# Attention loop of a transformer stack: steps reordered, window by GpSimd selects in the first attention

**Profiler page.** One profiled execution on the slowest core, in us unless ns is written; L12 is line 12 of the kernel. 1 busy time (PEld: TensorE's weight loads), 2 busy tenths in 40 slices (PEclk: granted clock), 3 DMA queues, 4 the chain that ended last, 5 costly groups with the idle time before them and its releaser, 6 DMA issues. The chain is left out here.

```text
span 2042.1 us, 40835 instructions
## 1 busy us (share of the span) xinstructions
PE 1818.8 (89%) x16076; PEld 1319.7 (65%) x16076; DVE 1502.2 (74%) x3131; ACT 1148.0 (56%) x1942; POOL 207.6 (10%) x175
## 2 busy tenths in 40 slices
PE   7959358996799999999999999988988798699997
PEld 6844145665377777766767777755665466588886
DVE  6987887667777777777777777687766777688885
ACT  3535753556366666666666665535552555377774
POOL 0001400000000000000000000000000100156664
PEclk9979779998999999999999999999998999799999
DMA  6120001002100000000000000010001001778885
GB/s 223 47 79 1 0 0 53 2 3 94 42 22 22 22 22 22 22 22 22 22 22 22 22 1 1 1 52 2 3 21 56 1 3 49 211 235 240 249 254 117
DMA packets 85037, 117.54 MB, mean 58 GB/s; under 512 B 11760, under 2 KB 70576, under 8 KB 84720
## 3 DMA queue, kind: packets, MB, share of 16 engines
q1 hardware_dynamic: 76016, 102.82, 15.6%
q0 software_dynamic: 8832, 12.11, 2.9%
HBM read 99.95 MB, written 14.96 MB: 56 GB/s over the span
## 5 line engine op out<-in xcount | busy, mean ns | idle before, releaser
L2637 PE MATMUL sl_ps_eo<-sl_w,sl_hT 128*128 128x256 f16 x3072 | 353.1, 273 | 0.8 <-DVE sl_hT L2880 0.7
L2614 PE MATMUL sl_ps_h<-sl_slot_inT,sl_w 128*128 128x512 f16 x1536 | 338.1, 379 | 0.5 <-ACT sl_h L2757 0.5
L2637 PEld LDWEIGHTS sl_ps_eo<-sl_w,sl_hT 128*128 128x128 f16 x3072 | 298.2, 98 | 36.1 <-DVE sl_hT L2880 1.3
L2757 ACT ACTIVATE sl_h<-sl_ps_h,sl_b1T 128x512 f32<-128x512 f32 x256 | 175.7, 687 | 170.1 <-PE sl_ps_h L2614 163.1
L2614 PEld LDWEIGHTS sl_ps_h<-sl_slot_inT,sl_w 128*128 128x128 f16 x1536 | 149.7, 98 | 176.2 <-ACT sl_h L2757 2.4
L2880 DVE TENSOR_TENSOR sl_hT<-sl_h,sl_hT 128x512 f16<-128x512 f32 x256 | 176.8, 692 | 102.2 <-ACT sl_hT L2760 97.8
L1149 DVE TENSOR_REDUCE at_neg_max<-at_ps 128x8 bf16<-128x1024 f32 x96 | 116.9, 1221 | 69.0 <-PE at_ps L831 69.0
L2143 PE MATMUL mo_ps_h<-mo_xgT,mo_w 128*128 128x256 f16 x1104 | 125.6, 274 | 5.4 <-issue 4.2
L2894 DVE SCALAR_TENSOR_TENSOR sl_result<-sl_ps_eo,sl_b 128x256 f32<-128x256 f32 x128 | 54.3, 424 | 97.7 <-PE sl_ps_eo L2637 93.4
L1224 POOL MEMSET at_v<- 128x2048 f32 x6 | 10.7, 1817 | 1123.1 <-POOLq L85 1123.1
L2154 PE MATMUL mo_ps_eo<-mo_w,mo_hT 128*128 128x256 f16 x1104 | 124.3, 273 | 0.6 <-DVE mo_y L2395 0.6
(11 more groups left out here) (441 smaller groups left out, 3674.9 us busy)
## 6 DMA issues: line engine op xcount, KB each, us to landing
mo_w_raw<-in_L_ffn_W SPq DMA_DIRECT2D x46, 1024.0 KB, 8.7
sl_w_in<-in_L_ffn_w SPq DMA_DIRECT2D x16, 1024.0 KB, 5.5
at_ctxT<-ctx_pairs SPq DMA_DIRECT2D x9, 512.0 KB, 7.3
mo_b<-in_L_ffn_b SPq DMA_DIRECT2D x23, 128.0 KB, 4.2
ac_attention_w<-L_attention_w SPq DMA_DIRECT2D x3, 768.0 KB, 12.4
w_pairs<-ac_w_pair SPq DMA_DIRECT2D x3, 768.0 KB, 3.2
ac_ctx_all<-in_ctx SPq DMA_DIRECT2D x4, 512.0 KB, 8.2
ctx_pairs<-ac_ctx_pair SPq DMA_DIRECT2D x4, 512.0 KB, 2.6
```

The lines of the kernel that those rows point to most:

```text
L2614: last = pe.matmul(ps_h[:, j % 2], w1[:, e % 2, w, k, j * P:(j + 1) * P], slot_inT[:, q % 2, x, k].rearrange("p b s -> p (b s)"), start=(k ...
L2637: last = pe.matmul(ps_eo[:, b % 2, 0:D], hT[:, hp, j, b * P:(b + 1) * P], w2[:, e % 2, w, j], start=(j, a) == (0, 0), stop=(j, a) == (HJ - ...
L2757: act.activation(h[:, j % 2], ps_h[:, j % 2], ACT.Gelu, bias=b1T[:, q // G4, j:j + 1], scale=1.0 / W_SCALE).then_inc(h_ready, 1)
```

**Old kernel.**

| what | value |
|---|---|
| median of three runs | 2043.6 us |
| the profiled execution, its time and its span | 2044.04 us, 2042.1 us |
| busy share of the span: TensorE, VectorE, ScalarE, GpSimd | 89%, 74%, 56%, 10% |
| one turn, windowed layer: scores (L851) start at 420.93 and 426.94 us | 6.01 us |
| one turn, rotary layer: scores start at 1670.26 and 1675.33 us | 5.07 us |
| normalising: reciprocal (L1155), product (L1158), mean | 0.253 us, 0.425 us |
| a maxima reduction (L1149) at 1671.18 us, until VectorE's next start at 1672.31 us | 1.13 us |
| bias addition on VectorE (L1102), mean | 0.415 us |
| output projection (L895), four matmul records | 1.03 us |

**Task.**

```python
x = x + _L1_xattn_ref(_layernorm(x, axis=-1), ctx_1024, ctx_1024, ...)   # windowed

def _L1_xattn_ref(query, key, value, Wq, bq, Wk, bk, Wv, bv, Wo, bo):
    WINDOW = 64
    Q = (query @ Wq.T + bq).reshape(b, s, N_HEADS, HEAD_DIM).transpose(0, 2, 1, 3)
    K = (key @ Wk.T + bk).reshape(b, s, N_HEADS, HEAD_DIM).transpose(0, 2, 1, 3)
    V = (value @ Wv.T + bv).reshape(b, s, N_HEADS, HEAD_DIM).transpose(0, 2, 1, 3)
    scores = jnp.einsum('bhqd,bhkd->bhqk', Q, K) * scale
    mask = _window_mask(s, WINDOW)            # |query - key| <= 64
    scores = jnp.where(mask[None, None], scores, jnp.float32(-jnp.inf))
    attn = jax.nn.softmax(scores, axis=-1)
    out = jnp.einsum('bhqk,bhkd->bhqd', attn, V)
    return out.transpose(0, 2, 1, 3).reshape(b, s, D_MODEL) @ Wo.T + bo
```

**Change tried.** TensorE's turn is reordered, with further batches between the steps: weighing the values, maxima, transposition of the attended values, of the sums, of the maxima, output projection, scores, shift. The transposed maxima lie in columns of bank 6 that nothing reads, `neg_max` has two buffers, and the maxima of batch 1 use banks 6, 7, 0 and 1. The bias additions move from VectorE to GpSimd. In the windowed layer the f32 scores no longer get the window; GpSimd sets the weights outside it to zero after the exponentials, with four `affine_select` a batch.

```diff
-        neg_max = t.sb("neg_max", [P, R, 32], BF16)
+        neg_max = t.sb("neg_max", [P, 2, R, 32], BF16)
...
-        ps_max = ps_a[:, 0, 0:P // 2].bitcast(BF16)
+        ps_max = ps[:, 6].bitcast(BF16).rearrange("p (k i) -> p k i", i=2 * 32)[:, :, 2 * UNREAD:2 * UNREAD + P // H]
...
-        def max_banks(n):
-            return 2 * (n + 1) % RING
+        def max_bank(n, r):
+
+            return (6, 7, 0, 1)[r] if n == 1 else ring_bank(2 * (n + 1) % RING, r)
...
             def maxima(n):
...
                 enough(pe, max_ready, 2 * n)
                 enough(pe, prob_ready, 2 * (n - 2) + 1)
+                if n == 1:
+                    pe.wait_ge(maxT_ready, 1)
                 if windowed:
-                    add_window(first, range(R))
+                    add_window(n)
...
             def turn_maxima(n):
                 pe.wait_ge(max_ready, 2 * n + 2)
-                enough(pe, attT_ready, n - 2)
...
             def scores(n):
...
                 enough(pe, prob_ready, 2 * n)
-                if n + 1 < B:
+                if 1 <= n < B - 1:
                     pe.wait_ge(max_ready, 2 * n + 3)
-                if windowed:
-                    add_window(first, range(R))
...
             def weigh_values(n):
 
-                pe.wait_ge(prob_ready, 2 * (n + 1))
+                if windowed:
+                    pe.wait_ge(masked, 4 * (n + 1))
+                else:
+                    pe.wait_ge(prob_ready, 2 * (n + 1))
                 if n == 0:
                     pe.wait_ge(ones_made, 2)
                 enough(pe, att_ready, n)
+                pe.wait_ge(maxT_ready, min(n + 2, B))
...
             def turn_attended(n):
                 pe.wait_ge(att_ready, n + 1)
-                enough(pe, out_added, n)
+                enough(pe, attT_ready, n)
+                enough(pe, out_added, n - 1)
...
             def output(n):
                 pe.wait_ge(attT_ready, n + 1)
-                pe.wait_ge(maxT_ready, min(n + 4, B))
+                enough(pe, out_added, n)
...
-            for n in range(B + 3):
-                if n < B:
-                    turn_maxima(n)
-                if n == 1:
-                    hold_clock(pe, env, ps[:, 6, 0:P], 2)
+            turn_maxima(0)
+            for n in range(B + 4):
+                if 2 <= n < B + 2:
+                    weigh_values(n - 2)
                 if n + 1 < B:
                     maxima(n + 1)
+                if n == 1:
+                    hold_clock(pe, env, ps[:, 7, 0:P], 4)
+                if 3 <= n < B + 3:
+                    turn_attended(n - 3)
                 if 2 <= n < B + 2:
                     turn_sums(n - 2)
-                if n >= 3:
-                    output(n - 3)
-                if n < 2:
-                    hold_clock(pe, env, ps[:, 6, 0:P], 4)
+                if 1 <= n < B:
+                    turn_maxima(n)
+                if n >= 4:
+                    output(n - 4)
                 if n < B:
                     scores(n)
-                if 2 <= n < B + 2:
-                    turn_attended(n - 2)
-                if n < B:
                     shift(n)
-                if 1 <= n <= B:
-                    weigh_values(n - 1)
...
             maxima_out(0)
-            for n in range(B + 2):
-                if n >= 2:
-                    attended_out(n - 2)
-                if n < B:
-                    exponentials(n, 0)
-                if 1 <= n <= B:
-                    sums_out(n - 1)
-                if n + 1 < B:
-                    maxima_out(n + 1)
-                if n < B:
-                    exponentials(n, 1)
+            for n in range(1, B + 3):
+                if n <= B:
+                    exponentials(n - 1, 0)
+                if 2 <= n < B + 2:
+                    sums_out(n - 2)
+                if n <= B:
+                    exponentials(n - 1, 1)
+                if n < B:
+                    maxima_out(n)
+                if n >= 3:
+                    attended_out(n - 3)
...
             def maxima(n, pair):
                 dve.wait_ge(max_made, n + 1)
-                enough(dve, max_turned, n)
+                enough(dve, max_turned, n - 1)
...
             def normalise(n):
                 link = Links(dve, att_link, 1, n)
                 dve.wait_ge(sums_turned, n + 1)
+                dve.wait_ge(maxT_ready, min(n + 3, B))
...
             def add_output(n):
                 dve.wait_ge(out_made, n + 1)
+                dve.wait_ge(attT_ready, min(n + 2, B))
                 dve.wait_ge(bo_added, n + 1)
...
-            for n in range(B + 3):
+            for n in range(B + 4):
                 if n + 1 < B:
                     maxima(n + 1, 0)
-                if n < B:
-                    add_bias(n)
+                    maxima(n + 1, 1)
                 if 2 <= n < B + 2:
                     normalise(n - 2)
-                if n >= 3:
-                    add_output(n - 3)
-                if n + 1 < B:
-                    maxima(n + 1, 1)
+                if n >= 4:
+                    add_output(n - 4)
+                if n >= 4:
+                    restate(n - 4)
                 if n == AHEAD + 3:
                     normal_ahead(dve, t, env, 1, restated, AHEAD, rows_only=windowed)
-                if n >= 3:
-                    restate(n - 3)
...
         def _(pool):
...
+            def add_bias(n):
+                pool.wait_ge(max_ready, 2 * n + 2)
+                pool.wait_ge(t.xn_ready, n + 1)
+                if windowed:
+                    enough(pool, masked, 4 * n)
+                pool.tensor_tensor(t.X[:, n], t.X[:, n], bo[:], ALU.add).then_inc(bo_added, 1)
...
+            for n in range(B):
+                add_bias(n)
+                if windowed:
+                    pool.wait_ge(bo_added, n + 1)
+                    for pair in range(2):
+                        pool.wait_ge(prob_ready, 2 * n + pair + 1)
+                        for half in range(2):
+                            rows = slice(P // 2 * half, P // 2 * (half + 1))
+                            far = slice(P // 2 * (1 - half), P // 2 * (2 - half))
+                            heads = probT[rows, n % 2, 2 * pair:2 * pair + 2].rearrange("p r j q -> p (r j) q")[:, :, far]
+                            sign = 1 - 2 * half
+                            enough(pool, masked, 4 * n + 2 * pair + half)
+                            pool.affine_select(heads, heads, pattern=[[0, 2 * HR], [-sign, P // 2]], compare_op=ALU.is_ge, fill=0.0,
+                                               base=0, channel_multiplier=sign).then_inc(masked, 1)
```

More of the change, by code:

```diff
@@ L619 @@
 FIRST_MAXIMA = 2
+UNREAD = DH + 4
 def ring_bank(first, r):
@@ L692, in attention @@
             consts.append((window, "window"))
+            masked = t.sem("masked")
         if rotary:
@@ L803, in turn_x, with add_window @@
                 last.then_inc(x_turned, 1)
-            def add_window(first, banks):
+            def add_window(n):
                 half = P // 2
-                for r in banks:
+                for r in range(R):
                     for part in range(2):
@@ L810, in add_window @@
                         outs = slice(half - half * part, P - half * part)
-                        bank = ring_bank(first, (r + 2 * part) % R)
+                        bank = max_bank(n, (r + 2 * part) % R)
                         pe.matmul(ps[outs, bank].rearrange("p (j a k) -> p j a k", j=HR, a=2)[:, :, part],
@@ L816, in maxima @@
             def maxima(n):
-                first = max_banks(n)
                 if n == 0:
@@ L830, in maxima @@
                         rows = slice(32 * r, 32 * r + 32)
-                        last = pe.matmul(ps[:, ring_bank(first, r), j * P:(j + 1) * P], QT_max[rows, j // 2, n, j % 2], KT_max[rows, j // 2, n],
+                        last = pe.matmul(ps[:, max_bank(n, r), j * P:(j + 1) * P], QT_max[rows, j // 2, n, j % 2], KT_max[rows, j // 2, n],
                                          start=not windowed, stop=True, skip_group_check=windowed)
@@ L836, in turn_maxima @@
                 pe.wait_ge(max_ready, 2 * n + 2)
-                enough(pe, attT_ready, n - 2)
-                pe.transpose(ps_max, neg_max[:].rearrange("p r i -> p (r i)"), ident_b[:]).then_inc(max_turned, 1)
+                pe.transpose(ps_max, neg_max[:, n % 2].rearrange("p r i -> p (r i)"), ident_b[:]).then_inc(max_turned, 1)
             def scores(n):
@@ L852, in scores @@
                                   QT[rows, c, n].rearrange("p a l -> p (a l)"),
-                                  start=c == 0 and not windowed, stop=False, skip_group_check=True)
+                                  start=c == 0, stop=False, skip_group_check=True)
             def shift(n):
@@ L1009, in maxima_out @@
                 enough(act, shifted, n)
-                act.activation(neg_maxT[:], ps_max, ACT.Copy).then_inc(maxT_ready, 1)
```

(15 more changed lines are left out.)

**After the run.** New time over old: 0.9917, so faster.

The changed kernel takes 2025.65 us (median; 2023.64 to 2029.27) beside 2043.03 us of the kernel before: a ratio of 0.9917, 95% interval 0.9901 to 0.9932, so 17.4 us less. Its profiled execution took 2024.85 us with a span of 2023.1 us, 19.0 us under the span before.

What follows compares the result with a forecast made beforehand. TensorE was taken to bound the kernel, with a cycle through VectorE setting the new turn: 16 us from shorter turns, 4 to 5 us back for the longer pipeline, 11 to 12 us less, so 2032 us, between 2020 and 2046.

Steps and rivals of the forecast that it cites:

- shorter turns: All three loops, some 14 steady turns each: 0.27 us less a turn in two layers, 0.6 us in the windowed, 16 us together.
- longer pipeline: Each layer's loop: the pipeline is one batch longer, about 1.5 us a layer, 4 to 5 us back.
- Issue time at shape changes: TensorE's turn: putting full-array steps and 32-row steps side by side saves about half of some 1.5 us of gaps.
- a turn of 4.5 us by itself: TensorE in the batch loop: without the cycle through VectorE it alone would turn in 4.5 us.
- The second window addition: Windowed layer on TensorE: one of two window additions goes, 8 overlapping matmuls of 0.27 us, 0.6 us a turn together.
- The forecast cycle: Batch loop: weighing, maxima, two VectorE reductions of 1.13 us, normalising, weighing set the turn: 4.8 us, 5.4 with the window.
- The selects: GpSimd, windowed layer: four selects of 0.8 to 1.0 us each and a bias addition just fit into 5.4 us.
- The 2051 us: Strongest contrary case, windowed layer: selects of 1.6 us make GpSimd's turn over 7 us, 16 us more; slower overall had 0.17.

**Why the prediction was right in sum, and which steps were off.**

**The outcome.** 2032 us with a range of 2020 to 2046 was forecast, 2025.65 us was measured. The main cause is shorter turns of TensorE's pipelined loop, one batch a turn. A windowed turn fell from 6.01 to 5.25 us, of which 0.55 us is one window addition taken off TensorE; a turn of the other two layers fell from 5.07 to 4.69 or 4.77, by the new order with the bias additions on GpSimd. From the first scores to the last that took 10.8, 2.5 and 5.4 us out of the three loops (88.68 to 77.92, 74.71 to 72.18, 76.06 to 70.67), 18.7 us in the profiled executions. The full and the rotary layer differ only in their first four turns: the last eleven lost 3.8 us in both. The first four took 1.3 us more in the full layer, where their mean granted clock was 1.00 before and 0.92 after, and 1.6 us less in the rotary one, with 0.91 before and 1.00 after.

The forecast was 11 to 12 us less: 16 us from shorter turns, 4 to 5 us back for a longer pipeline. The profiles show 18.7 us from the turns, 4.7 and 3.8 us that it did not have, and 8.2 us back, 19.0 us in all. That the misses partly offset each other is luck.

**Issue time at shape changes: right in kind, the size by estimate.** The forecast was that putting steps of one tile shape side by side saves about half of 1.5 us of gaps a turn, and leaves TensorE a turn of 4.5 us by itself. One added full-array matmul of zeros cost 0.06 us a turn inside the full-array group and 0.28 us between two 32-row steps, so two more shape changes cost 0.22 us. The Trainium skill says in TensorEngine Tiling (Tiling Modes, Key Properties) that changing the tiling mode drains the engine; the traces agree, with 0.33 us of idle time ahead of that matmul. A rotary turn had seven changes and now has four, so by that price the order saved 0.33 us, not half of 1.5. It also ended a wait in the kernel before, for ScalarE's copy of the weighed values:

```profile
1673.88 0.42 PEld L881 LDWEIGHTS at_ps<-early_ident,at_sumsT 128*128 128x128 f32 x4 [0.28 <-ACT at_sumsT L1028]
```

In the windowed layer 0.10 us stood there, so 0.18 us was waiting. 5.07 less 0.33 and 0.18 is 4.56 us; the changed turn of 4.73 us on the mean, less some 0.2 us of waiting for the first exponential, is 4.53. So the 4.5 us hold by estimate, though half of 1.5 us off 5.07 would have been 4.3.

**The second window addition: right.** It was put at 0.6 us a turn. With the window back on TensorE in the new order a windowed turn took 5.80 instead of 5.25 us, and the kernel 2031.8 us, 0.9948 of the kernel before, where the whole change has 0.9917. With the selects alone in the old order the turn was 5.64 us and the kernel 2037.6 us (0.9975): there TensorE ran into VectorE's additions, so that part of the change paid fully only with the rest.

**What sets the new turn: the step that failed.** The forecast said that a cycle gets in first (weighing, the maxima's wait for the first exponential, both reductions, normalising, weighing), at 4.8 us and 5.4 us with the window. The changed kernel has 4.69 or 4.77 and 5.25. The number is close by luck, as two cycles of nearly the same length run here, and the one that was forecast is not the owner. With the normalising moved between the reductions, which takes 1.14 us out of it, turns stayed at 4.69 and 5.25 us; only the 4.77 of every second turn became 4.69. What is left is the shorter way round: shift, first exponential, maxima, which start 0.15 us after it ends, TensorE's further steps, shift. The forecast cycle stands just below: with a bias addition of 0.34 us put back on VectorE it did set the turn, with 4.88 to 4.91 and 5.44 us. The weighing came late there, so that the maxima followed it by 1.04 us instead of 1.24: that is the 0.2 us of waiting for the exponential. Moving the additions to GpSimd was thus worth 0.17 to 0.19 us a turn.

**The selects: mis-sized on the safe side.** 0.8 to 1.0 us each was estimated, 0.656 us was measured, and two of them took 1.38 us. Four and a bias addition of 0.73 us leave room in 5.25 us, so GpSimd does not set the turn. The 2051 us that the forecast gave for selects of 1.6 us leave out its own 4 to 5 us for the longer pipeline.

**The start of the loop: missed.** The first scores no longer wait for batch 1's maxima. From the first transposed maxima to the first scores took 3.01, 2.24 and 2.77 us before and 1.48, 0.90 and 0.91 us after: 4.7 us gained that the forecast did not have.

**The longer pipeline: near in two layers, three times too small in the third.** 1.5 us a layer was forecast. From the last scores to the end of the loop took 11.98 us before in every layer, and then 13.74 and 13.73 us in the full and rotary layers but 16.63 us in the windowed one: 8.2 us together. With the window back on TensorE and no selects the windowed end took 14.3 us, so most of its excess comes with the selects; the last section shows how.

**Outside the loops: not foreseen.** 18.7 plus 4.7 less 8.2 is the 15.2 us that the loops lost. The remaining 3.8 us of the 19.0 us between the two profiles lie elsewhere, above all in the stretch ahead of the rotary loop, 139.5 to 134.2 us with the granted clock at 0.94 and 0.97. The variants had 133.5 to 137.0 us there. Whether the change moves the clock there or only met better moments was not settled. It also blurs the kernel times: the variant that normalises between the reductions has no longer turns than the changed kernel and yet took 2028.49 us (0.9946 of the kernel before).

**What to carry to other kernels.**

Where TensorE is full and the idle time before its steps is "issue", look at the tile shapes in their order: grouping equal shapes was worth about 0.1 us per avoided change here. Taking work off the bounding engine pays in full only if the next limit is far; take that limit out by itself to see who owns the turn. A longer pipeline is paid once at its end, and what stands in the queues there, such as a statistics chain beside another engine's work, can make that end much longer.

**What the runs showed of the hardware.**

The end of the windowed loop after the change, on the timeline:

```profile
446.91 0.17 DVE L146 TENSOR_SCALAR at_ln_var<-ahead_meanvar 128x12 f32<-128x12 f32 x1
446.97 2.92 POOL L1252 TENSOR_SCALAR_AFFINE_SELECT at_probT<-at_probT 64x512 f32<-64x512 f32 x4 [0.90 <-POOL X L1232]
447.11 0.53 DVE L147 TENSOR_TENSOR at_ln_var<-at_ln_var,ahead_meanvar 128x12 f32<-128x12 f32 x1
...
448.63 0.53 DVE L155 TENSOR_TENSOR at_ln_tmp<-at_ln_tmp,at_ln_var 128x12 f32<-128x12 f32 x1
...
449.94 0.17 DVE L155 TENSOR_TENSOR at_ln_tmp<-at_ln_tmp,at_ln_var 128x12 f32<-128x12 f32 x1
...
451.26 0.42 DVE L1161 TENSOR_TENSOR at_att<-at_ps,at_inv_sum 128x256 f32<-128x256 f32 x1
...
451.79 1.08 PE L879 MATMUL at_ps<-at_probT,at_v 128*32 128x128 f32 x32 [2.75 <-issue]
...
454.48 1.91 PE L901 MATMUL at_ps<-at_wo,at_attT 128*128 128x256 f32 x4
```

The chain that prepares the next layer norm's statistics (lines 143 to 156) now holds up the normalising on VectorE, and the last weighing starts 0.11 us after that ends (451.26 + 0.42): TensorE idles 2.75 us. Four operations of the chain, of 128x12, took 0.51 to 0.53 us while GpSimd selected; the product of line 155 is among them, with 0.53 us, and took 0.17 us afterwards. With the window back on TensorE and no selects, the same chain in the same place took 0.17 us in every one of these operations, and TensorE idled 0.82 us:

```profile
455.58 0.17 DVE L147 TENSOR_TENSOR at_ln_var<-at_ln_var,ahead_meanvar 128x12 f32<-128x12 f32 x1
...
456.40 0.17 DVE L155 TENSOR_TENSOR at_ln_tmp<-at_ln_tmp,at_ln_var 128x12 f32<-128x12 f32 x1
...
458.87 1.08 PE L877 MATMUL at_ps<-at_probT,at_v 128*32 128x128 f32 x32 [0.82 <-issue]
```

So it is the selects beside it that slow the chain. The Trainium skill says in SBUF — State Buffer (Who interferes with whom) that a VectorE instruction with two SBUF inputs, or in a two-port mode, contends with a GpSimd instruction that reads SBUF. The trace fits that for the slow ones of lines 147, 154 and 155, which read two operands from SBUF; line 152 reads one. Which of the two conditions held it up, and that the ports are the cause, no run here shows.

The output projection at 454.48 took 1.91 us where it takes 1.03 us otherwise: TensorE's clock had fallen to the lower of its two levels after the idle stretch (granted clock 0.50 from 454 to 456 us, 1.00 up to 452). The whole loop shows a granted clock of 0.98, for 1.00 before the change; the variant that normalises between the reductions shows 0.94 there, and 98.6 us for the loop instead of 96.0, with the same turns of 5.25 us.
